# Attention weights turned by a DMA transpose instead of by TensorE

**Profiler page.** The page is one execution under the profiler, slowest core; times in us unless marked ns, Lnnn a source line. Parts: engine busy times, 40 slices in busy tenths (PEclk is TensorE's granted clock), DMA queues, the critical chain, the costliest instruction groups (busy, mean ns, idle before and its releaser), DMA issues.

```text
span 1905.4 us, 38530 instructions; the slowest of 8 cores (1900.0 to 1905.4 us)
## 1 busy us (share of the span) xinstructions
PE 1773.5 (93%) x12432; PEld 873.6 (46%) x12432; DVE 1062.4 (56%) x1995; ACT 960.0 (50%) x3009; POOL 475.7 (25%) x338
## 2 busy tenths in 40 slices
PE   0197999999999999999999999999999999999966
PEld 0043445445454444445444544545444544545433
DVE  1113655646475655647475664747466575746554
ACT  0061455464655556554555556465555556555552
POOL 1000422222122222312232232323322231322232
PEclk9998999999999999999999999999999999999977
DMA  9921020121203011120202012120301212010201
GB/s 170 186 76 45 23 90 23 57 78 45 89 24 111 2 67 67 57 78 33 102 24 84 29 57 78 46 89 23 112 2 57 78 45 89 23 67 13 73 7 56
DMA packets 31004, 117.90 MB, mean 62 GB/s; under 512 B 4192, under 2 KB 4192, under 8 KB 29280
## 3 DMA queue, kind: packets, MB, share of 16 engines
q1 hardware_dynamic: 28800, 101.82, 15.1%
q0 software_dynamic: 2016, 13.63, 4.3%
HBM read 95.51 MB, written 33.55 MB: 68 GB/s over the span
## 4 chain that ended last, share of the span: by engine, by line
PE 89%; ACT 4%; another core or an unknown queue 3%; DVE 2%; DMA 1%; issue 1%; SPq 0%; DVEq 0%; ACTq 0%
PE B L377 22%; PE B L492 12%; PE B L522 12%; PE B L534 12%; PE B L389 11%; PE B L496 3%; PE B L446 3%; PE B L466 2%; PE B L474 2%; PE B L365 2%; ACT Ex L846 2%; PE B L419 2%; PE B L356 2%; PE B L453 1%; DMA x_ring<-L_attn_hidden_states 1%
## 5 line engine op out<-in xcount | busy, mean ns | idle before, releaser
L846 ACT ACTIVATE Ex<-B,negm 128x128 bf16<-128x128 f32 x1024 | 363.5, 381 | 461.6 <-DVE negm L695 457.4
L322 POOL TENSOR_TENSOR Ex<-Ex,rz 128x1024 bf16<-128x1024 bf16 x128 | 242.6, 1895 | 1089.0 <-DVE rz L723 1081.4
L826 ACT ACTIVATE H_rot<-B,b_f 128x512 bf16<-128x512 f32 x512 | 349.3, 687 | 210.4 <-PE B L522 210.1
L522 PE MATMUL B<-P_fm,V 128*128 128x512 bf16 x1024 | 301.9, 379 | 1.5 <-DVE P_fm L661 1.5
L534 PE MATMUL B<-H_rot,U 128*128 128x512 bf16 x1024 | 296.7, 379 | 0.9 <-ACT H_rot L826 0.9
L492 PE MATMUL B<-wo,attn 128*128 128x512 bf16 x1024 | 250.2, 388 | 1.0 <-DVE attn L732 0.9
L377 PE MATMUL B<-xn_fm,wq 128*128 128x512 bf16 x1024 | 240.8, 379 | 2.2 <-ACT q_fm L833 1.8
L389 PE MATMUL B<-wv,xn_fm 128*128 128x512 bf16 x1024 | 240.7, 379 | 0.1
L377 PE MATMUL B<-xn_fm,wk 128*128 128x512 bf16 x1024 | 240.7, 379 | 0.0
L334 POOL TENSOR_TENSOR out_st<-out_st,bob 128x1024 f32<-128x1024 f32 x64 | 151.4, 2385 | 325.2 <-DMA out_st<-L_attn_hidden_states 320.9
L846 ACT ACTIVATION_READ_ACCUMULATOR Ex<-B,negm 128x1 f32 x1024 | 225.4, 220 | 0.0
(11 more groups left out here) (68 smaller groups left out, 1951.3 us busy)
## 6 DMA issues: line engine op xcount, KB each, us to landing
x_ring<-L_attn_hidden_states SPq DMA_DIRECT2D x64, 512.0 KB, 6.0
out_st<-L_attn_hidden_states SPq DMA_DIRECT2D x64, 512.0 KB, 4.0
out<-out_st SPq DMA_DIRECT2D x64, 512.0 KB, 2.7
V<-L_ffn_V POOLq DMA_DIRECT2D x2, 1024.0 KB, 25.4
U<-L_ffn_U POOLq DMA_DIRECT2D x2, 1024.0 KB, 32.1
wq<-L_attn_wq POOLq DMA_DIRECT2D x2, 1024.0 KB, 47.8
wk<-L_attn_wk POOLq DMA_DIRECT2D x2, 1024.0 KB, 60.7
wv<-L_attn_wv POOLq DMA_DIRECT2D x2, 1024.0 KB, 77.2
```

The source lines that it names most:

```text
L322: gp.tensor_tensor(e, e, rz1[:, 8 * (n % 2):8 * (n % 2) + 8].unsqueeze(2) .to_broadcast([128, 8, 128]), ALU.mult).then_inc(p_norm, 1)
L522: mm = pe.matmul(out[:], V1[:, (g * 2 + rc) * 128:(g * 2 + rc + 1) * 128], P_fm[:, rc * 512:(rc + 1) * 512], start=(rc == 0), stop=(rc == 1))
L826: ac.activation(H_rot[:, (g % 4) * 512:(g % 4) * 512 + 512], B[b][:], AF.Gelu_apprx_tanh, bias=b1_f[:, g:g + 1]).then_inc(read[b], 1)
L846: ex = ac.activation(Ex[n % 2][:, (4 * r + p) * 128:(4 * r + p + 1) * 128], B[S_EVEN + r][:, p * 128:(p + 1) * 128], AF.Exp, bias=negm[:, ...
```

**Old kernel.**

- time, median of 3 runs: 1907.38 us (1906.64 to 1907.64)
- profiled execution: time, span of its slowest core: 1906.82 us, 1905.4 us
- TensorE matmuls busy: 1773.5 us (93%)
- VectorE busy: 1062.4 us (56%)
- ScalarE busy: 960.0 us (50%)
- GpSimd busy: 475.7 us (25%)
- mean granted TensorE clock: 0.985
- moved by DMA: 117.90 MB, mean 62 GB/s

**Computes.**

```python
xn = layernorm(x)                               # [8, 8192, 1024]
q, k, v = proj(wq), proj(wk), proj(wv)          # 16 heads of 64, chunks of 128 tokens
a_intra = softmax(q @ k^T * scale)              # 128 x 128 within a chunk, per head
intra = a_intra @ v
k_means, v_means = k.mean(chunk), v.mean(chunk)
a_inter = softmax(where(causal, q @ k_means^T * scale, -inf))   # over the chunks so far
inter = a_inter @ v_means
attn = (intra + inter) @ wo + bo
ffn = gelu((xn @ U1) @ V1 + b1) @ U2 @ V2 + b2
out = x + attn + ffn
```

**Modification.**

`Ex` grows from 1024 to 1536 columns, and its last 512 are the means' weights `A2`, which so become double-buffered. `AT` grows in the same way, and `A2T` is its last third. SyncE issues one DMA transpose of 128 x 1536 bf16 elements for each half-chunk, into twelve 128x128 blocks. It waits for both divisions of GpSimd and, as `AT` is a single buffer, for the `av` matmuls of the half-chunk before. The transposes on TensorE and the copies on VectorE go, and with them a PSUM bank fill of the ring for each half-chunk. The stores and the residual loads of a round are issued after the transposes of steps 4 and 6.

```diff
-    Ex = [sb(f"Ex{j}", [128, 1024], BF16) for j in range(2)]
-    AT = sb("AT", [128, 1024], BF16)
+    Ex = [sb(f"Ex{j}", [128, 1536], BF16) for j in range(2)]
+    A2 = [Ex[j][:, 1024:1536] for j in range(2)]
+    AT = sb("AT", [128, 1536], BF16)
-    A2 = sb("A2", [128, 512], BF16)
-    A2T = sb("A2T", [128, 512], BF16)
+    A2T = AT[:, 1024:1536]
...
+            def turn(n):                                  # on sync
+                sp.wait_ge(p_norm, n + 1)
+                sp.wait_ge(p_a2, n + 1)
+                if n:
+                    sp.wait_ge(*full_of(("av", n - 1)))
+                sp.dma_start_transpose(out=AT[:].rearrange("p (b r) -> p b r", b=12),
+                                       in_=Ex[n % 2][:]).then_inc(d_tr, 16)
...
-                store(4 * i)
-                load_res(4 * i + 3)
-                store(4 * i + 1)
-                load_res(4 * i + 4)
+                for s in range(8):
+                    turn(8 * i + s)
+                    if s == 4:
+                        store(4 * i)
+                        load_res(4 * i + 3)
+                    elif s == 6:
+                        store(4 * i + 1)
+                        load_res(4 * i + 4)
...
             def normalise(n):                             # on gpsimd
-                if n:
-                    gp.wait_ge(*full_of(("t2", n - 1)))
+                if n >= 2:
+                    gp.wait_ge(d_tr, 16 * (n - 1))
...
-            def turn(n):                                  # on tensor
-                free_for(pe, ("t", n))
-                pe.wait_ge(p_norm, n + 1)
-                for h in range(8):
-                    mm = pe.transpose(bf(TB)[:, h * 128:(h + 1) * 128],
-                                      Ex[n % 2][:, h * 128:(h + 1) * 128], ident_b[:])
-                mm.then_inc(full[TB], 1)
-                key = ("t2", n)
-                free_for(pe, key)
-                pe.wait_ge(p_a2, n + 1)
-                for p in range(4):
-                    mm = pe.transpose(bf(bank[key][0])[:, p * 128:(p + 1) * 128],
-                                      A2[:, p * 128:(p + 1) * 128], ident_b[:])
-                mm.then_inc(full_of(key)[0], 1)
...
             def av(n):
-                pe.wait_ge(*read_of(("t", n)))
+                pe.wait_ge(d_tr, 16 * (n + 1))
...
-                pe.wait_ge(*read_of(("t2", n)))
...
-            def turn_out(n):                              # on vector
-                ve.wait_ge(*full_of(("t", n)))
-                ve.tensor_copy(AT[:], bf(TB)).then_inc(read[TB], 1)
-                b = bank[("t2", n)][0]
-                ve.wait_ge(*full_of(("t2", n)))
-                ve.tensor_copy(A2T[:], bf(b)[:, 0:512]).then_inc(read[b], 1)
...
             def exponentials(n, r):                       # on scalar
                 if n >= 2 and r == 0:
-                    ac.wait_ge(*full_of(("t", n - 2)))
+                    ac.wait_ge(d_tr, 16 * (n - 1))
```

More of the change, by code:

```diff
@@ L30 @@
 VR = 6
-FFN_AT = {1: "out21", 2: "turn", 6: "av", 9: "out30", 11: "out31", 13: "vm",
+FFN_AT = {1: "out21", 6: "av", 9: "out30", 11: "out31", 13: "vm",
           16: "xnt0", 20: "xnt1", 24: "xnt2", 28: "xnt3"}
@@ L44, in fill @@
         table[key] = (bank, fills[bank])
-    def turn(n):
-        fill(("t", n), TB)
-        fill(("t2", n))
     def ffn(i, first):
@@ L59, in ffn @@
                 fill(("o", i - 1, 2, 1))
-            elif at == "turn":
-                turn(8 * i - 1)
             elif at == "av":
@@ L81, in attention @@
                 fill(("qk", i + 1, 2 * s))
-            if s:
-                turn(n - 1)
             if more:
@@ L114, in bank_table @@
     fill(("o", nsc - 1, 2, 1))
-    turn(8 * nsc - 1)
     fill(("av", 8 * nsc - 1), AVB)
@@ L199, in build_nc @@
     d_cst, d_bob = sem("d_cst"), sem("d_bob")
-    d_u1, d_v2 = sem("d_u1"), sem("d_v2")
+    d_u1, d_v2, d_tr = sem("d_u1"), sem("d_v2"), sem("d_tr")
     d_v1 = [sem("d_v1a"), sem("d_v1b")]
@@ L319, in normalise @@
                 c = n // 2
-                e = Ex[n % 2][:].rearrange("p (h k) -> p h k", h=8)
+                e = Ex[n % 2][:, 0:1024].rearrange("p (h k) -> p h k", h=8)
                 gp.wait_ge(v_rz, n + 1)
@@ L324, in normalise @@
                 gp.wait_ge(v_rz2, n + 1)
-                if n:
-                    gp.wait_ge(*full_of(("t2", n - 1)))
-                gp.tensor_tensor(A2[:].rearrange("p (h j) -> p h j", h=8)[:, :, 0:c + 1],
+                if n >= 2:
+                    gp.wait_ge(d_tr, 16 * (n - 1))
+                gp.tensor_tensor(A2[n % 2].rearrange("p (h j) -> p h j", h=8)[:, :, 0:c + 1],
                                  E2[:].rearrange("p (h j) -> p h j", h=8)[:, :, 0:c + 1],
@@ L751, in _ @@
             ve.memset(vm[:], 0.0)
-            ve.memset(A2[:], 0.0)
+            for j in range(2):
+                ve.memset(A2[j], 0.0)
             ve.memset(eps[:], 1e-5)
@@ L781, in _ @@
                     o_out(i - 1, 2, 1)
-                    turn_out(n)
                     k_means(i)
@@ L794, in _ @@
                     shift2(n)
-                    if s:
-                        turn_out(n - 1)
                     inverses(n)
```

**Outcome.** Change in run time: -3.5%.

The changed kernel takes 1840.19 us (median of 4 runs, 1839.46 to 1842.77) against 1907.51 us in the same comparison: a ratio of 0.965, 95% interval 0.9635 to 0.9665. That is 67 us less. In some executions the cores of one die run longer at a lower granted clock; the ratios and the medians of the experiments leave these out. Each ratio is against the kernel before, measured beside it. Beside the experiments that kernel took 1908.6 us, so a difference from the 1840.19 us of the changed kernel is good to about 1 us.

A forecast was written before the change was run, and what follows sets the result against it. The prediction took TensorE to bound the kernel in the attention steps: 1907 us less 80 us of freed transposes plus 15 us of waits gives 1842 us, range 1822 to 2220 us.

The forecast's parts named there:

- 86 us freed, 80 us of them where they count: TensorE: twelve transposes, 0.67 us, leave each of 128 half-chunks; about 86 us, some 80 us in the first 15 rounds.
- bought almost nothing: Last round: without projections to fill the steps, the softmax chain sets the pace, so little of the freed TensorE time counts.
- The transfer takes 2 to 4.5 us: SyncE's queue: one 384 KB transpose, taken to run like a copy, scaled by bytes from 512 KB copies landing in 2.7-6.0 us.
- that it just fits: Between GpSimd's end of the means' weights and the V matmuls: 2 to 4.5 us of transfer fits in about 4.5 us.
- the step that was looked at: Shortest attention step: weights ready at 974.96 us, V matmuls start at 980.10 us; 5.1 us, about 4.5 us without transposes.
- 15 us for waits: Allowance of about 15 us for waits in the short step, behind a store or a load, and in the last round.
- the sum of 1842 us: Whole kernel: 1907 us less 80 us of freed TensorE time plus 15 us of waits gives 1842 us.
- The other side: Attention steps: the DMA transpose runs far slower than a copy and the kernel gets slower, up to near 2180 us; chance 0.46.
- a transfer of 11 us: Slow case: a step becomes 12 us, 3.3 us more in some 105 steps, ending near 2180 us with savings taken off.
- The reuse of the one `AT` buffer: A transpose starts only after the matmuls before it; if slow, a step lasts the transfer plus about 1 us.

**Why the prediction was right.**

**The main cause.** TensorE is the limit in the rounds before the last (busy for 599.1 of the 600 us from 1000 to 1600 us before the change), and the change takes twelve transposes of 0.67 us for each half-chunk out of its stream. With those transposes put back alone, fed from a constant tile and read by nobody, while the DMA still turned the weights, the kernel took 1909.84 us, no less than before the change (ratio 1.0007, 0.9996 to 1.0017). With VectorE's two copies put back alone it took 1848.63 us. The freed TensorE time is the gain; VectorE's freed 129 us are worth 8 us of it at most.

**86 us freed, 80 us of them where they count: right.** The rounds before the last became 66.1 us shorter, which is 120 x 0.67 = 80.4 us less 13.1 us of TensorE waits for the weights, to within 1.2 us. In the last round there are no projections for TensorE to work on; the trace has 29.9 us of waits for the transpose there, where 16.9 us were waits for the copy into `AT`, and the round is 78.4 us long instead of 79.9 us. The transposes of the eight half-chunks saved there, 5.4 us, bought almost nothing, as was said: with them put back the round took 78.1 us.

**The transfer takes 2 to 4.5 us: right; that it just fits: right for the step that was looked at.** The transpose of 384 KB landed in a median of 3.7 us, between a 512 KB store at 3.2 us and a 512 KB load at 5.1 us. The half-chunk of the short step, the third of a round, offered 4.15 us from the end of the division to the matmuls, and in most rounds they started without a wait. The prediction took this distance for the shortest, and it is not: at the first half-chunk of a round it was 3.4 us once the transposes were gone, by rows of the kernel before, and there the transfer did not fit. Scaling copies by their bytes was an estimate that no row of a transpose backed; it held. The Trainium skill says the same in "Advanced Engine Details and Errata", section "X-Bar Transpose (TRN2)": transpose DMAs on this chip run as fast as regular ones. The trace agrees for the time to landing, with 3.7 us among copies of 3.2 to 5.1 us; by bytes such copies would take 2.4 to 3.8 us for 384 KB, so it is at their slow end. The Trainium skill's page "VectorE: DVE Perf Modes", section "The three transpose paths", gives 1309 ns for one 128x128 block by DMA; an estimate that adds up twelve of them comes to 15.7 us. The 3.7 us measured for all twelve show that the blocks do not add up like that here.

**15 us for waits: right in size, mostly wrong in place.** The prediction put them in the short step, behind a store or a load, and in the last round. In the trace 13.1 us of waits stand before the last round, and 9.9 us of them at the first half-chunk of a round, which the prediction had not looked at. That the sum of 1842 us came within 2 us of the measured time is in this term luck. With that half-chunk's V matmuls moved behind 1.9 us of other TensorE work the kernel took 1832.98 us, 7 us less, and 8.7 us of the waits were gone. The short step's half-chunk holds two waits, of 0.54 and 0.33 us. Behind a load there is a single long one, 2.36 us. The last round's longer waits cost nothing net.

**The other side, a transfer that runs far slower than a copy: it did not happen, but a loss was nearer than a transfer of 11 us, which the prediction priced, suggested.** No row of the kernel before showed a DMA transpose, and the prediction gave the slower side a chance of 0.46. With each transpose issued twice, so that the weights came some 1.9 us later and twice as many bytes were turned, the kernel took 1927.66 us, ratio 1.0096 (1.0075 to 1.0118) against the kernel before. The reuse of the one `AT` buffer, which the prediction named as the limit of a step, is not what cost the time first: SyncE's queue stood for it 14 times there, 8.2 us in total, and never in the changed kernel, while TensorE waited 110.0 us for the weights. The 14 longest waits before the last round, 2.4 to 2.9 us, stood at the first half-chunk, where little TensorE work lies between the division and the matmuls, and after ten of them the granted clock was at its lower level for some microseconds. Whether a second `AT` buffer would help was not tried.

**What to carry to other kernels.**

When one engine's rows stand back to back, work taken off it is worth its length from start to start, not the busy sums of the engines that it also relieves: here 0.67 us a step counted, and 1.1 us of VectorE hardly did. Before moving such work to a DMA, compare the shortest distance in the timeline between the producer's end and the consumer's start with the landing of a copy of that size, and look at the first step of every stage too, since it has another filling than the rest. Here a landing 0.3 us ahead of the matmuls was enough in most rounds while the transfer stood alone on its queue; a second transpose ahead of it was enough to lose everything.

**What the runs showed of the hardware.**

- One transpose of 128 x 1536 bf16 holds SyncE's queue for 1.45 us at its issue, where the issue of a 512 KB load takes 0.33 us and that of a store 0.44 us (medians). The 200,690 packets that the page counts more than before are 1,568 for each transpose, nearly all under 512 B; the share of the 16 DMA engines that the queue uses rose from 15.1% to 31.3%, and the copies beside it still landed in medians of 3.2 to 5.1 us (2.7 to 6.0 us before). By an estimate from these shares a transpose of 384 KB holds the 16 engines for 2.2 us ((31.3% of 1837.8 us - 15.1% of 1905.4 us) / 128) and a copy of 512 KB for 1.5 us (15.1% of 1905.4 us / 192), so about twice as long for each byte, although it lands as soon.
- The granted clock can fall inside an otherwise full stage, and in these runs the length of the wait alone does not say when. With each transpose issued twice, TensorE ran at 1.2 GHz for some microseconds after ten of the 14 waits of 2.37 to 2.91 us at the first half-chunks (granted 0.58 and 0.56 in two stretches of 4 us at the one of 2.69 us, then 1.00 again); with VectorE's copies put back it did so after a wait of 1.58 us (granted 0.79 in 8 us, eight matmuls of 128x512 in 3.23 us). After waits of 1.74 and 2.36 us in the changed kernel, and after others of 2.45 to 2.76 us with each transpose issued twice, it stayed at 2.4 GHz. Where the clock fell, eight such matmuls took up to 3.59 us instead of 1.89 us. At the wait of 2.69 us the two stretches lost 4 x (0.42 + 0.44) = 3.4 us beside the wait, so such a wait can cost about twice itself; most of the falls cost half of that, 1.7 us (granted 0.79 in 8 us).
